# A four-network graph kernel: the end of the second norm moved from VectorE to GpSimd

### What is the reference?

```python
for l in range(3):
    scores = leaky(x @ aw[l,:d] [:,None] + x @ aw[l,d:] [None,:] + ab[l])
    attn = softmax(where(mask, scores, -inf))
    h = layernorm(x + attn @ x, g1[l], beta1[l])
    ff = gelu(h @ W1[l] + b1[l]) @ W2[l] + b2[l]
    x = layernorm(h + ff, g2[l], beta2[l])        # the second norm
```

### What was edited?

GpSimd gets `norm2`, which makes the four subtractions and scalings of the second norm in place right after the root, ahead of both gains. VectorE's `norm2_end` is gone. VectorE's `residual2` now waits for `x_chain`, the first half of `gain2` (its only reader of `z2`), in place of `x_stored`, its second half. GpSimd's loop of two steps per turn is written out.

```diff
@@ GpSimd
+            def norm2(s):
+                eng.wait_ge(rstd2_ready, s + 1)
+                for g in range(G):
+                    ins = eng.tensor_scalar(z2[:, g, :], z2[:, g, :], mv2[:, g, 0:1], rstd2[:, g:g + 1],
+                                            ALU.subtract, ALU.mult)
+                ins.then_inc(z2_ready, 1)
+
             def gain2(s, l):
@@ step
                 if there(t - 1):
                     root(var2_ready, rstd2_ready, ve2, rstd2, t - 1)
+                    norm2(t - 1)
                 if ends:
@@
-            two_by_two(eng, step, NG - NG_FIRST + 2, LAST + 2)
+            for t in range(NG - NG_FIRST + 2, LAST + 2):
+                step(t, t % 2)
@@ VectorE, residual2
                     eng.wait_ge(hb_ready, t + 1)
-                    wait(eng, x_stored, t)
+                    wait(eng, x_chain, t)
@@
-            def norm2_end(t):
-                if there(t):
-                    eng.wait_ge(rstd2_ready, t + 1)
-                    for g in range(G):
-                        ins = eng.tensor_scalar(z2[:, g, :], z2[:, g, :], mv2[:, g, 0:1], rstd2[:, g:g + 1],
-                                                ALU.subtract, ALU.mult)
-                    ins.then_inc(z2_ready, 1)
@@ step
-                if ends:
-                    norm2_end(t - 1)
                 gelu_low(t, 3)
@@
                 if ends:
                     moments3(t - 2)
-                else:
-                    norm2_end(t - 1)
                 head_low(t + 1, 1 - own)
@@ after the steps
-            norm2_end(STEPS - 1)
```

### What does the profiler show before the change?

One profiled execution on the slowest core, in us unless ns is written; L12 is line 12 of the kernel. 1 busy time (PEld: TensorE's weight loads), 2 busy tenths in 40 slices (PEclk: granted clock), 3 DMA queues, 4 the chain that ended last, 5 costly groups with the idle time before them and its releaser, 6 DMA issues.

```text
span 1825.9 us, 35130 instructions
## 1 busy us (share of the span) xinstructions
PE 1644.1 (90%) x10748; PEld 1190.4 (65%) x10748; DVE 1525.0 (84%) x4605; ACT 1276.7 (70%) x2753; POOL 926.3 (51%) x650
## 2 busy tenths in 40 slices
PE   3698989999999999999999998998948999999985
PEld 3466666767767776776776665665636777767763
DVE  4488998899888889888889898888868888888872
ACT  2588877877777777777777786776726667677664
POOL 1346655654455554445565664675534445445432
PEclk9799999999999999999999999999979999999997
DMA  8301000010000000000000000000000011010001
GB/s 286 98 24 36 17 23 11 6 35 0 0 0 0 0 0 0 0 0 0 27 29 25 13 24 24 13 24 26 27 6 1 18 36 33 21 36 18 30 24 35
DMA packets 49871, 46.85 MB, mean 26 GB/s; under 512 B 2432, under 2 KB 48176, under 8 KB 49776
## 3 DMA queue, kind: packets, MB, share of 16 engines
q1 hardware_dynamic: 48656, 42.92, 7.6%
q0 software_dynamic: 400, 1.97, 0.3%
q10 hardware_dynamic: 720, 0.81, 0.1%
HBM read 37.29 MB, written 8.39 MB: 25 GB/s over the span
## 4 chain that ended last, share of the span: by engine, by line
PE 53%; DVE 17%; ACT 15%; issue 9%; POOL 4%; DVEq 1%; DMA 1%; ACTq 0%; POOLq 0%
PE bank L981 18%; PE bank L994 16%; DVE junk L1306 4%; PE bank L1088 3%; PE bank L1054 3%; ACT bank L729 3%; ACT gt L727 2%; DVE z L1350 2%; PE bank L1044 2%; DVE gt L1375 2%; PE bank L969 2%; POOL xin L614 2%; PE bank L1064 2%; PE bank L949 2%; ACT z L712 1%
## 5 line engine op out<-in xcount | busy, mean ns | idle before, releaser
L994 PE MATMUL bank<-w2h,gt 128*128 (+1 forms) x3072 | 568.5, 274 | 2.7 <-DVE b1c L1289 2.7
L981 PE MATMUL bank<-ht,w1h 128*128 128x512 f16 x1536 | 463.2, 384 | 63.3 <-DVE gt L1375 62.5
L727 ACT ACTIVATE gt<-bank,b1c 128x512 f16<-128x512 f32 x384 | 262.8, 684 | 263.9 <-PE bank L981 262.9
L994 PE MATMUL bank<-w2l,gt 128*128 (+1 forms) x1536 | 420.2, 274 | 0.0
L1375 DVE TENSOR_TENSOR gt<-bank,gt 128x512 f16<-128x512 f32 x384 | 259.3, 685 | 99.7 <-ACT bank L729 99.5
L994 PEld LDWEIGHTS bank<-w2h,gt 128*128 128x128 f16 x3072 | 301.8, 98 | 58.4 <-DVE b1c L1289 3.1
L479 POOL TENSOR_TENSOR rstd<-ve,half 128x4 f32<-128x4 f32 x96 | 98.0, 1020 | 461.6 <-DVE ve L1340 378.7
L981 PE MATMUL bank<-ht,w1l 128*128 128x512 f16 x768 | 294.1, 383 | 0.0
L981 PEld LDWEIGHTS bank<-ht,w1h 128*128 (+1 forms) x1536 | 147.1, 98 | 177.0 <-issue 39.8
L729 ACT ACTIVATE bank<-bank,b1c 128x512 f32<-128x512 f32 x384 | 251.6, 655 | 0.0
L994 PEld LDWEIGHTS bank<-w2l,gt 128*128 128x128 f16 x1536 | 150.9, 98 | 43.5 <-issue 0.3
(11 more groups left out here) (203 smaller groups left out, 3390.2 us busy)
## 6 DMA issues: line engine op xcount, KB each, us to landing
xs<-in_x SPq DMA_DIRECT2D x16, 512.0 KB, 4.6
xin<-in_x SPq DMA_DIRECT2D x16, 512.0 KB, 3.7
out<-xin SPq DMA_DIRECT2D x16, 512.0 KB, 3.2
adji<-in_adj SPq DMA_DIRECT2D x28, 256.0 KB, 3.7
xin<-in_L_gnn_W SPq DMA_DIRECT2D x8, 512.0 KB, 3.8
gt<-in_L_gnn_W SPq DMA_DIRECT2D x2, 1024.0 KB, 17.8
z<-in_adj SPq DMA_DIRECT2D x4, 256.0 KB, 8.0
hb<-in_L_gnn_W SPq DMA_DIRECT2D x1, 1024.0 KB, 9.2
```

What stands on the lines that cost most here:

```text
L727: eng.activation(gt[:, 0, m, :], hid[HID[m]][:, :], ACT.Gelu, scale=1.0 / WS, bias=b1c[:, l, m:m + 1]).then_inc(gh_done, 1)
L981: ins = eng.matmul(hid[HID[m]][:, :], w[:, l, k, m * 128:(m + 1) * 128], ht[own][:, a, k, :], start=(n == 0), stop=(n == 3 * KD - 1))
L994: ins = eng.matmul(pair(ff, g), gt[:, a, k, g * N:(g + 1) * N], w[:, l, k, :], start=(k == 0 and a == 0 and w is w2h and g % 2 == 0), stop ...
```

### How long did it take before?

| what | value |
|---|---|
| median of 3 runs | 1830.48 us |
| profiled execution | 1827.79 us, span 1825.9 us |
| PE busy | 1644.1 us (90%) |
| DVE busy | 1525.0 us (84%) |
| ACT busy | 1276.7 us (70%) |
| POOL busy | 926.3 us (51%) |
| PE busy in 100-400, 400-900, 950-1330 us | 275.88 of 300, 496.47 of 500, 345.66 of 380 us |
| PE waited for DVE's `gt` (L1375), 60-400, 400-900, 950-1350 us | 31.3, 2.8, 28.4 us |
| the second norm's end, L1428, all 192 | 158.6 us, mean 886 ns |
| the same, 400-900 us, min/median/max | 399/1131/2516 ns |
| the same, 1000-1350 us, min/median/max | 402/406/414 ns |
| column products, L1306, 400-900 us, min/median/max | 412/421/426 ns |
| late low half on POOL, L529, in one early step | 257.52 to 259.83 us |

### What did the forecast say?

TensorE, busy 496 of 500 us in the loop, was taken to wait on VectorE's slackless sequence to block 0's low half; 44 + 66 + 24 = 134, less some 10, about +124 us: 1954 us, range 1885 to 2005.

### What happened to the run time?

Run time went up by 12.2%.

The changed kernel took 2055.69 us (median of 4 runs, 2048.51 to 2057.06) against 1829.18 us of the kernel before beside it: a ratio of 1.1223, 95% interval 1.1185 to 1.1261. That is 226 us slower, where 124 us were forecast; the profiled execution spans 2055.3 us.

What follows compares the result with a forecast made beforehand.

Steps and rivals of the forecast that it cites:

- VectorE's relief: The change takes 4.15 us per step off VectorE, mostly becoming waiting for ScalarE; some 10 us gained in all.
- the work on GpSimd: Four two-operation scalings of 128x256 added on GpSimd ahead of gain1 and gain2, estimated at 4.0 to 4.6 us.
- gain2 would meet the column products: On GpSimd gain2 ends about 3.5 us later, beside VectorE's products; these, block 0's low half and TensorE come 3.3 us later.
- The sum: 13 early steps x 3.4, 20 loop steps x 3.3, 12 end steps x 2: 134, less some 10, about +124 us.
- The end steps: In steps with ends, gain1 and the root behind it shift by about 3 us, part slack: 12 x 2 = 24 us.
- The strongest way to the other side: GpSimd's scalings near 1.5 us, gain2 ends before the products, a third of TensorE's 60 us wait goes: 1810 us; faster 0.06.

### Why the direction was right and the size was not

**Main cause.** Moving the second norm's end to GpSimd put 4.83 us ahead of its two gains, so that gain2 (the second norm's gain and shift, two operations on GpSimd) ran while VectorE made its column products (eight multiplications with sums per step, L1306 of before). Beside a GpSimd operation a product took up to 2.56 us instead of 0.41, the eight together 6.3 us instead of 3.0. The low half of a gelu that VectorE makes behind them (block 0) frees the bank that TensorE's block 2 writes, so TensorE stalled for 3.4 or 3.6 us in each loop step, and its clock was halved for 5.5 us behind nearly every stall, which cost about 2.6 us more. With gain2 held back on GpSimd until the products were through, and no work taken off, the loop step fell from 30.7 to 25.5 us (before: 24.7) and the kernel from 2055.7 to 1934.9 us (before: 1829.2), although gain2 then ended 4.2 us later still.

**That VectorE's relief would bring little: right.** The freed time became a wait of 4.44 us for ScalarE ahead of a later low half, where before had 0.35. With the scaling cut to 4 columns, all else as changed, the kernel took 1847.2 us: no gain even with most of the scaling's time taken away. The 10 us that the forecast took off for this relief are seen in no run.

**That the work on GpSimd would take 4.0 to 4.6 us: slightly low.** It took 4.83 us (four of 1.22 us).

**That gain2 would meet the column products and delay the low half of block 0 by 3.3 us: right.** It came 3.5 us later, counted from an earlier low half (block 5). The Trainium skill states the rule in "SBUF — State Buffer", section "Who interferes with whom": an operation of VectorE with two SBUF inputs contends with a GpSimd operation that reads SBUF, one in a two-port mode contends with GpSimd too, and whichever issues first holds the shared ports while the other is blocked. The traces agree: 2.56 us for a product beside gain2's 2.41, and 2.37 us instead of 0.23 for a scaling of 4 columns beside its 2.35 (in which mode that scaling ran, no run shows). The low halves, which read one operand from PSUM, kept their 0.69 us.

**The sum: the step that failed.** It charged each step with the delay alone, 3.4, 3.3 and 2 us in early, loop and end steps, as if TensorE went on at its old pace behind the stall. It does not: in the loop the granted clock was 1.00 before the stall, 0.50 (1.2 of 2.4 GHz) from within it until 5.5 us behind it, and so the step grew by 6.0 us. With TensorE given 3.6 us of unused matmuls in place of the stall, the clock stayed at 1.00 in the loop and the kernel took 1983.7 us, 72 us less: that is most of the 102 us by which the forecast (124 us) fell short of the measured 226. For the 33 early and loop steps 110 us were forecast and 192 measured; with the stall filled they cost 123. The Trainium skill says in "TensorE: Matmul & The Clock Gate", section "What's actually happening", that the clock depends on how busy TensorE was of late; the trace agrees, with the 1.03 us that two matmuls took behind the stall instead of 0.60.

**The end steps: a term too small.** 24 us were forecast for 12 steps, 40 were measured for 13. These are the steps at the end of the first network, which carry the entry to the second one. There gain1 (the first norm's gain and shift) comes last on GpSimd and meets the products (one took 2.56 us beside the second half of gain1), and ScalarE's wait for the third norm's root behind it grew from 21.1 us (10 waits) to 63.8 us (12 waits). TensorE's waits for low halves grew from 25.3 to 52.6 us, and its granted clock averaged 0.95 instead of 0.98, by estimate some 13 of the 40 us (0.05 of 406 us less 0.02 of 366). That is read from the trace; no run was made on it, so the cause of this part stays open.

**The strongest way to the other side** supposed that GpSimd's four scalings take 1.5 us together, and came to 1810 us. With the scalings cut to 4 columns they took 1.47 us and the kernel 1847.2 us: even then most early steps cost 3.3 us more each, as their stalls grew from 2.8 - 3.0 to 3.2 - 3.4 us and the half clock came behind them.

### What carries over to other kernels?

Work moved to GpSimd is not only priced by its length: everything behind it on GpSimd moves too, so look for VectorE operations with two SBUF operands (or small SBUF scalings) in the place to which it moves, and for a wait without slack behind those. When a stall of several us is added to a TensorE that had run without pause, add the clock's fall to the sum, from rows that show it. A semaphore wait that only holds GpSimd back until VectorE is through can pay: here it gave back 121 of the 226 us.

### What did the runs show that was not expected?

The clock's share was nearly three quarters of the stall's own (2.6 beside 3.6 us per step). With the scalings cut to 4 columns, early stalls that were some 0.5 us longer made a step 3.3 us longer (27.3 to 30.6 us). Yet the length of a stall alone did not tell the clock: in the changed kernel one stall of 3.42 us had the full clock behind it and its step took 27.9 us, where other stalls of 3.42 us had 5.6 us at the half clock behind them. A scaling of 4 columns stands still as long as a product of 256 (2.37 beside 2.56 us), so a collision avoided at one instruction reappears at the next. On GpSimd one two-operation scaling of 128x256 with operands per partition took 1.22 us, about as much for each column as two passes of a tensor-tensor operation (2.35 us for 1024 columns).
